# A two-layer sequence model: maxima two pairs ahead, grouped row sums, and value products first in the second layer

**Profile.** How to read it: one execution, slowest core, us unless ns; L and a number is a source line. 1 busy time by engine, 2 the same in 40 slices (tenths; PEclk the granted TensorE clock), 3 DMA queues, 4 the chain that set the end, 5 groups by cost and what they waited for, 6 DMA issues and landing times.

```text
span 1583.2 us, 21231 instructions
## 1 busy us (share of the span) xinstructions
PE 1297.7 (82%) x6420; PEld 679.1 (43%) x6424; DVE 840.2 (53%) x1642; ACT 668.8 (42%) x1296; POOL 501.0 (32%) x493
## 2 busy tenths in 40 slices
PE   5199969996999698898898888988898888716996
PEld 3054544454456344552234522452235422404785
DVE  5077338624862585284557365736565554384340
ACT  2087328644843683154445244524444343001321
POOL 1153215322522350033436044343335243001322
PEclk9599979997999798998999899999999999857998
DMA  7800260044006202000002000200011002200643
GB/s 233 98 1 0 55 67 0 0 76 44 0 0 98 22 1 82 0 0 1 1 1 55 14 14 1 55 14 15 1 34 21 14 28 79 82 0 26 189 137 76
DMA packets 45165, 64.66 MB, mean 41 GB/s; under 512 B 3362, under 2 KB 40050, under 8 KB 44324
## 3 DMA queue, kind: packets, MB, share of 16 engines
q1 hardware_dynamic: 41572, 57.40, 16.9%
q0 software_dynamic: 3520, 6.37, 1.8%
HBM read 51.00 MB, written 12.75 MB: 40 GB/s over the span
## 4 chain that ended last, share of the span: by engine, by line
PE 61%; DVE 12%; issue 12%; ACT 5%; POOL 4%; DMA 3%; SPq 1%; DVEq 0%; ACTq 0%; POOLq 0%
PE PS L369 7%; PE PS L384 6%; PE PS L578 6%; PE PS L558 5%; PE PS L1274 4%; PE PS L941 4%; PE PS L1256 4%; DVE negm L675 3%; PE PS L800 3%; PE PS L882 3%; PE PS L888 3%; PE PS L360 3%; DMA k_stack<-pen_rows 3%; ACT ring L428 2%; PE PS L539 2%
## 5 line engine op out<-in xcount | busy, mean ns | idle before, releaser
L428 ACT ACTIVATE ring<-ring,negmax 128x512 f32<-128x512 f32 x256 | 182.2, 713 | 123.6 <-DVE negmax L457 123.1
L675 DVE TENSOR_REDUCE negm<-PS 128x2 f32<-128x1024 f32 x128 | 156.7, 1224 | 145.7 <-PE PS L539 145.7
L457 DVE CUSTOM_DVE_ANT_0 ring<-PS,kl_stack 128x512 f32<-128x512 f32 x256 | 165.8, 685 | 100.4 <-PE PS L360 97.9
L369 PE MATMUL PS<-ident,ring 128*128 128x128 f32 x1024 | 143.5, 286 | 13.3 <-ACT ring L428 10.9
L369 PEld LDWEIGHTS PS<-ident,ring 128*128 128x128 f32 x1024 | 115.6, 146 | 84.9 <-ACT wq1buf L416 28.6
L726 POOL TENSOR_TENSOR kl_stack<-q_stack 128x1024 f32<-128x1024 f32 x32 | 75.1, 2347 | 207.9 <-ACT q_stack L649 140.0
L360 PE MATMUL PS<-k_stack,q_stack 97*128 (+1 forms) x256 | 77.0, 409 | 71.6 <-DMA k_stack<-pen_rows 68.7
L493 POOL TENSOR_SCALAR kl_stack<-vals,scale_now 128x2048 f32<-128x2048 f32 x64 | 126.3, 1974 | 13.0 <-POOL scale_now L491 13.0
L941 PE MATMUL PS<-wq1buf,hT 128*128 128x512 f32 x256 | 121.3, 602 | 4.5 <-ACT hT L274 4.5
L1037 POOL TENSOR_TENSOR ring<-w0buf,ring 128x512 f16<-128x512 f32 x64 | 74.1, 1158 | 117.6 <-ACT ring L990 117.5
L558 PE MATMUL PS<-ring 64*128 64x512 f16 x768 | 109.7, 393 | 0.6 <-ACT q_stack L649 0.6
(11 more groups left out here) (185 smaller groups left out, 2314.5 us busy)
## 6 DMA issues: line engine op xcount, KB each, us to landing
qk_parts<-ring SPq DMA_DIRECT2D x12, 512.0 KB, 2.9
q_stack<-qk_parts SPq DMA_DIRECT2D x24, 256.0 KB, 14.4
k_stack<-qk_parts SPq DMA_DIRECT2D x24, 256.0 KB, 16.1
q_stack<-inv_sums SPq DMA_DIRECT2D x6, 1024.0 KB, 9.3
q_stack<-in_L_cond_fc1s SPq DMA_DIRECT2D x4, 1024.0 KB, 5.0
q_stack<-in_L_cond_fc2s SPq DMA_DIRECT2D x4, 1024.0 KB, 7.9
k_stack<-in_L_cond_fc1s SPq DMA_DIRECT2D x4, 1024.0 KB, 5.1
k_stack<-in_L_cond_fc2s SPq DMA_DIRECT2D x4, 1024.0 KB, 8.4
```

The source lines that it names most:

```text
L369: mm = nc.tensor.transpose(PS[:, 4 + kt % 2, qq * P:(qq + 1) * P], probs[s.last_slot % 2][:, qq * L + kt * P:qq * L + (kt + 1) * P], ident ...
L428: nc.scalar.activation(p, p, ACT.Exp, bias=negmax[:, s.slot % 2, q:q + 1], scale=-1.0, accum_out=rsum[:, s.slot, q:q + 1]).then_inc(a0["ex ...
L457: nc.vector.tensor_tensor_reduce(probs[par][:, q * L:(q + 1) * L], PS[:, q, :], bias_ring[:, par * RB + q * L:par * RB + (q + 1) * L], -1. ...
L675: nc.vector.tensor_reduce(negm[:, n % 2, :, q], PS[:, 4:6, :], AX.X, ALU.max, negate=True)\
```

**Old kernel.**

| what | value |
|---|---|
| time of the profiled execution, us | 1585.03 |
| its span, us | 1583.2 |
| PE busy | 1297.7 us (82%) |
| DVE busy | 840.2 us (53%) |
| ACT busy | 668.8 us (42%) |
| POOL busy | 501.0 us (32%) |
| L675, one maximum on DVE | 1224 ns |
| L649, one exponential on ACT | 1023 ns |
| L726, one half sum on POOL | 2347 to 2351 ns |

**Task.**

```python
shift = silu(t) @ W_ada.T + b_ada
h = _ln(x, ln1_g, ln1_b) + shift
qkv = (h @ Wqkv.T).reshape(b, n, 3, H, HD)          # H 16, HD 64
q = _ln(qkv[:, :, 0].transpose(0, 2, 1, 3), qn_g, qn_b)
k = _ln(qkv[:, :, 1].transpose(0, 2, 1, 3), kn_g, kn_b)
v = qkv[:, :, 2].transpose(0, 2, 1, 3)
attn = softmax(einsum('bhnd,bhmd->bhnm', q, k) / sqrt(HD))
x = x + einsum('bhnm,bhmd->bhnd', attn, v).transpose(0, 2, 1, 3).reshape(b, n, H * HD) @ Wout.T
gate = softmax(x.reshape(-1, d) @ Wgate.T)
# top 256 tokens of each of 8 experts, their MLP, weighted and added back
```

**Patch.** Maxima: in pair p the products of maximum 3 of pair p + 1 and of maxima 0 to 2 of pair p + 2 are made, and the shift is turned in mid-pair into bank 6, which the value products use as well. Row sums: two pairs share one step; each of its four products fills 32 rows of bank 7 in place of 64. Projections: all eight value products come before the loop over queries and keys, in banks 6 and 0 to 3; GpSimd normalises in the loop's first eight steps; the output projection is made tile by tile among the loop's last turns and the first maxima.

```diff
         def turn_shift_pe(b, p):
+            n = b * PAIRS + p
+            nc.tensor.wait_ge(a1["shift_col"], n + 1)
+            if p == 1:
+                nc.tensor.wait_ge(a1["shift_row"], n)
+            elif p > 1:
+                nc.tensor.wait_ge(a1["raw"], n - 1)
             for q in range(QT):
                 for odd in range(2):
-                    mm = nc.tensor.matmul(PS[odd_rows(odd), 4, q * P:(q + 1) * P], shift_col[:, odd, q, :],
+                    mm = nc.tensor.matmul(PS[odd_rows(odd), 6, q * P:(q + 1) * P], shift_col[:, odd, q, :],
...
         def weigh_pe(b, p, kt):
...
-            if kt == 0 and n > 0:
+            if kt == 0 and p + 1 < PAIRS:
+                nc.tensor.wait_ge(a1["shift_row"], n + 2)
+            elif kt == 0:
                 nc.tensor.wait_ge(a1["raw"], n)
...
-        def sums_pe(b, p):
+        def sum_row(p, odd):
+            return (2 * (p % 2) + odd) * QW
+
+        def sums_pe(b, quad):
+            nc.tensor.wait_ge(a1["part_sum"], b * PAIRS + 2 * quad + 2)
+            where = one_first[:, :] if quad == 0 else one_at[:, QUADS - quad:QUADS - quad + QW]
+            for two in range(2):
+                for odd in range(2):
+                    row = sum_row(two, odd)
+                    mm = nc.tensor.matmul(PS[row:row + QW, 7, :], where, part_sum[two][:, odd, :],
+                                          start=(quad == 0), stop=(quad == QUADS - 1))
             mm.then_inc(a1["sums"], 1)

         def attn1_pe(b):
...
             for p in range(PAIRS):
                 scores_pe(b, p, 0)
                 shift_scores_pe(b, p, 0)
...
                 scores_pe(b, p, 1)
                 shift_scores_pe(b, p, 1)
+                if p + 1 < PAIRS:
+                    max_scores_pe(b, p + 1, 3)
+                if p > 0:
+                    weigh_pe(b, p - 1, 2)
                     weigh_pe(b, p - 1, 3)
+                if p + 2 < PAIRS:
+                    max_scores_pe(b, p + 2, 0)
                 scores_pe(b, p, 2)
                 shift_scores_pe(b, p, 2)
+                if p + 1 < PAIRS:
+                    turn_shift_pe(b, p + 1)
                 scores_pe(b, p, 3)
                 shift_scores_pe(b, p, 3)
+                if p + 2 < PAIRS:
+                    max_scores_pe(b, p + 2, 1)
+                weigh_pe(b, p, 0)
                 weigh_pe(b, p, 1)
+                if p > 0 and p % 2 == 0:
+                    sums_pe(b, p // 2 - 1)
+                if p + 2 < PAIRS:
+                    max_scores_pe(b, p + 2, 2)
...
         def attn1_act(b):
...
                 if p > 0:
                     copy_out(p - 1)
...
+                if p + 1 < PAIRS:
+                    copy_shift(p + 1)
                 exponentials(p, 2)
                 exponentials(p, 3)
-                if p + 1 < PAIRS:
-                    copy_shift(p + 1)
...
         def proj1_pe(b):
...
+            for v in range(2 * QT):
+                values(v)
+                if v == 2 and b > 0:
+                    sums_pe(b - 1, QUADS - 1)
+            for n in range(NS):
+                q = n % QT
+                if n < 4:
+                    nc.tensor.wait_ge(a1["v_sbuf"], b * 2 * QT + (4, 5, 7, 8)[n])
+                if n >= 4:
+                    nc.tensor.wait_ge(p1["qn"], b * NS + n - 3)
...
                 if n >= 3:
+                    turn(n - 3)
...
+                turn(NS - 3)
+                turn(NS - 2)
+                out1_pe(b - 1, 0)
+                turn(NS - 1)
+                out1_pe(b - 1, 1)
+                nc.tensor.wait_ge(p1["lo"], (b + 1) * NS)
+                max_scores_pe(b, 0, 0)
+                out1_pe(b - 1, 2)
+                max_scores_pe(b, 0, 1)
+                out1_pe(b - 1, 3)
+                max_scores_pe(b, 0, 2)
+                tokens_pe(b - 1)
+                max_scores_pe(b, 0, 3)
+                gate_pe(b - 1)
+                max_scores_pe(b, 1, 0)
+                turn_shift_pe(b, 0)
+                max_scores_pe(b, 1, 1)
+                max_scores_pe(b, 1, 2)
...
+        NORM_FROM = 0
...
-                if b > 0 and m >= NS - PAIRS:
-                    normalise_pool(b - 1, m - (NS - PAIRS))
+                if b > 0 and NORM_FROM <= m < NORM_FROM + PAIRS:
+                    normalise_pool(b - 1, m - NORM_FROM)
```

More of the change, by code:

```diff
@@ L109, in cond_seq_kernel @@
         half_sum = [kl32[:, r * 2 * L:(r + 1) * 2 * L].rearrange("p (o l) -> p o l", o=2) for r in (0, 1)]
-        part_sum = kl32[:, 4 * L:6 * L].rearrange("p (o l) -> p o l", o=2)
+        part_sum = [kl32[:, (4 + 2 * r) * L:(6 + 2 * r) * L].rearrange("p (o l) -> p o l", o=2) for r in (0, 1)]
         inv_rows = kl32[:, 4 * L:5 * L]
@@ L116, in cond_seq_kernel @@
         ident16 = sb("ident16", [P, P], fp16)
-        one_at = sb("one_at", [P, HD1 + PAIRS])
-        one_first = sb("one_first", [P, HD1])
+        QUADS, QW = H // 4, P // 4
+        one_at = sb("one_at", [P, QW + QUADS])
+        one_first = sb("one_first", [P, QW])
         oT = obuf[:, 0:JT * L].rearrange("p (j l) -> p j l", j=JT)
@@ L532, in max_scores_pe @@
             n = b * PAIRS + p
-            if q == 0 and n > 0:
-                nc.tensor.wait_ge(a1["shift_row"], n)
             if n * QT + q > 0:
@@ L661, in attn1_act, with maximum_dve, column_dve @@
                     copy_out(p - 1)
-                if b > 0 and p == 1:
+                if b > 0 and p == 3:
                     gate_act(b - 1)
+                if p + 1 < PAIRS:
+                    copy_shift(p + 1)
                 exponentials(p, 2)
                 exponentials(p, 3)
-                if p + 1 < PAIRS:
-                    copy_shift(p + 1)
             copy_out(PAIRS - 1)
-        def attn1_dve(b):
[L672 to L684, removed]
+        def maximum_dve(b, p, q):
+            n = b * PAIRS + p
+            nc.vector.wait_ge(a1["max_scores"], n * QT + q + 1)
+            nc.vector.tensor_reduce(negm[:, n % 2, :, q], PS[:, 4:6, :], AX.X, ALU.max, negate=True)\
+                .then_inc(a1["max"], 1)
+        def column_dve(b, p):
+            n = b * PAIRS + p
+            if n > 0:
+                nc.vector.wait_ge(a1["shift_turned"], n)
+            nc.vector.wait_ge(a1["max"], (n + 1) * QT)
+            nc.vector.tensor_scalar(shift_col[:, :, :, 0], negm[:, n % 2, :, :], 1.0 / SHIFT_UNIT, None, ALU.mult)\
+                .then_inc(a1["shift_col"], 1)
+        def attn1_dve(b):
             def total(p):
@@ L688, in total @@
                 nc.vector.wait_ge(a1["half_sum"], 2 * n + 2)
[L689 to L695, removed]
+                nc.vector.wait_ge(a1["sums"], n // 2)
+                nc.vector.tensor_tensor(part_sum[p % 2], half_sum[0], half_sum[1], ALU.add).then_inc(a1["part_sum"], 1)
             for p in range(PAIRS):
[L697 to L700, removed]
+                if p + 1 < PAIRS:
+                    maximum_dve(b, p + 1, 3)
+                    column_dve(b, p + 1)
                 if p > 0:
                     total(p - 1)
[L703 to L707, removed]
+                if p + 2 < PAIRS:
+                    maximum_dve(b, p + 2, 0)
+                    maximum_dve(b, p + 2, 1)
+                if b > 0 and p == 1:
                     norm_stats_dve(3, b - 1, lambda b, q: xs[:, q, :])
+                if b > 0 and p == 2:
                     gate_shift_dve(b - 1)
-                if b > 0 and p == 1:
+                if b > 0 and p == 3:
                     norm_scale_dve(3, b - 1, lambda b, q: xs[:, q, :])
+                if b > 0 and p == 4:
                     gate_dve(b - 1)
+                if p + 2 < PAIRS:
+                    maximum_dve(b, p + 2, 2)
                 if p == PAIRS - 2 and b + 1 < B:
@@ L727, in attn1_pool @@
                                             ALU.add).then_inc(a1["half_sum"], 1)
-                if b > 0 and p == 0:
+                if b > 0 and p == 1:
                     norm_pool(3, b - 1)
@@ L733, in invert_dve @@
         def invert_dve(b):
-            nc.vector.wait_ge(a1["sums"], (b + 1) * PAIRS)
+            nc.vector.wait_ge(a1["sums"], (b + 1) * QUADS)
             nc.vector.reciprocal(inv_rows, PS[:, 7, :]).then_inc(a1["inv"], 1)
@@ L738, in invert_sp @@
             nc.sync.wait_ge(a1["inv"], b + 1)
-            for odd in range(2):
-                nc.sync.dma_start(inv_dram[odd], inv_rows[odd * HD1:odd * HD1 + PAIRS, :]).then_inc(a1["inv_stored"], 16)
-            nc.sync.wait_ge(a1["inv_stored"], (b + 1) * 32)
+            for two in range(2):
+                for odd in range(2):
+                    row = sum_row(two, odd)
+                    nc.sync.dma_start(inv_dram[odd, two:PAIRS:2, :], inv_rows[row:row + QUADS, :])\
+                        .then_inc(a1["inv_stored"], 16)
+            nc.sync.wait_ge(a1["inv_stored"], (b + 1) * 64)
             for odd in range(2):
@@ L752, in finish1_pe @@
         def finish1_pe(b):
-            sums_pe(b, PAIRS - 1)
+            sums_pe(b, QUADS - 1)
```

(119 more changed lines are left out.)

42 lines of the change are left out of this document (3 added, 39 removed).

**Predicted.** TensorE was taken to set the pace in the second layer's attention, with waits as holes. From 1586 us, 64 for the pairs and 30 for three boundaries, 94 in all, were subtracted: 1492 us, range 1462 to 1530.

**Outcome.** New time over old: 0.9685, so faster.

The changed kernel took 1535.39 us (median of 4, 1534.65 to 1536.6) against 1585.83 us (median of 4) for the kernel before: a ratio of 0.9685, 95% interval [0.9668, 0.9701]. That is faster by 50 us, where 94 were forecast, and outside the forecast's range.

What follows compares the result with a forecast made beforehand.

Steps and rivals of the forecast that it cites:

- About 9.1 us a pair: Second layer's attention: a pair of heads falls from 11.43 to about 9.1 us, no wait above about 0.3 us.
- 32 such pairs, less 10 us, for 64 us: Second layer's attention: 2.3 us saved on each of 32 pairs, 74, less some 10 for first and last pairs and gate.
- the projection loop loses the value products that filled it: Between sequences: a loss set, with three more maxima before the first score, against the gain; net 10 us a boundary.
- 30 us for the ways between sequences: Three boundaries gain 10 us each, as GpSimd normalises early and the output projection alternates with the maxima.
- The way to slower: Chain through shared bank 6 and waits for maxima stretch a pair to 12.0 us: 1604 us; chance of slower 0.05.

**Why the prediction was wrong in size and right in direction.**

**The cause of the gain.** The kernel became 50 us faster because TensorE stopped waiting in two places of the second layer, and because its row sums took about half the time (0.99 us for two pairs, 0.86 for one before). Inside a pair of heads TensorE had waited 1.33 us for VectorE's maxima; in the first sequence it now waits for nothing after pair 0. Pairs 0 to 6 of the four sequences lost 36.6 us together; in the first sequence a pair went from 11.43 us to 8.72 and 9.71 by turns. Between sequences the output projection no longer waits 5.18 us for GpSimd's last block, and the first maxima lie among its tiles: 24.1 us over three ways, each counted from the first score product of pair 7 to that of the next sequence. The first sequence's first score came 10.4 us later and took that much back: 10.4 - 36.6 - 24.1 = -50.3 us, of the 50.4 by which the spans differ. Undoing the parts one by one shows each at work: GpSimd normalising late cost 28 us, the projection in one block 22, the old order of a pair 17, and sums on 64 rows 13. These do not add up to the gain, since a part undone meets what the others have left: with late normalising TensorE waited 8.04 us, longer than the 5.18 before the change.

**What came of the forecast's sum.** It was 64 us for the pairs and 30 for the ways, 94 in all. Measured are 40.7 for the pairs (36.6, and 4.1 from the pairs 7 at the head of the three ways), 20.0 for the rest of the ways, and 10.4 lost at the start of the first sequence.

**About 9.1 us a pair: right for the sequence it was taken from.** The forecast added up TensorE's own products in a pair and found no wait above 0.3 us left. In the first sequence pairs 1 to 4 take 8.72 and 9.71 us by turns, mean 9.2, and their rows carry no idle time. Four sums of 32 columns do run side by side: a step takes 0.99 us, and 1.82 us on 64 rows. (VectorE's work in a pair was put at 5 to 6 us; four maxima, a total and the scaled column come to 6.3, which changes nothing in the sum.)

**32 such pairs, less 10 us, for 64 us: the term that failed most.** 32 pairs at 2.3 us are 73.6; 40.7 came, so some 33 us were lost where the forecast had allowed 10. Three things are in the gap. Pair 0 of each sequence, counted as gaining 2.3, lost 1.7 to 2.2 us, 7.9 in all, which makes 17 us of the gap. It takes 11.6 to 11.8 us, at a granted clock of 0.62 to 0.64 where the kernel before had 0.73 to 0.87 (a group of six score products takes 1.48 us at the lower level and 0.81 later). With four value products held back, pair 0 of the last two sequences had a granted clock of 0.84 and took 9.85 and 9.82 us. Pair 7 has no maxima to wait for and gained 1.4 us, not 2.3 (6.4 us before and 5.0 now from its first score product to its last), and in the last sequence nothing of that reached the end: 5 us of the gap. And in sequences 2 to 4 the norm and the gate of the sequence before, on VectorE, delay maxima that TensorE now needs at once: two pairs take 10.89 and 11.76 us in place of 9.71. With this work moved to pairs 6 and 7 of the last sequence, its pairs 0 to 6 took 66.3 us in place of 70.1, so it costs 3.8 us a sequence, 11 in all. Before the change it lay in VectorE's waits and cost nothing: pairs 1 to 6 took 11.43 us in all four sequences.

**The start of the first sequence: a term that the sum left out.** The forecast named what value products first take away, "the projection loop loses the value products that filled it", but priced it only between sequences. In the first sequence the loop's end now has neither a projection nor values to fill it: TensorE waited 3.53 us for GpSimd's last block, the first maximum began at 725.28 us in place of 718.81, the granted clock stood at 0.50 from 719 to 739 us, and the first score came 10.4 us late. With four of the value products held back for that place, 7.1 us of it went. About the rest, 3.3 us, went when the old order of a pair was put back, where the three maxima of pair 1 do not stand before the first score; runs that share the changed kernel's start scatter there from 735.8 to 737.4 us. In the whole, holding the four back made the kernel 16.9 us faster still, 1518.5 us, against the 43 us by which the forecast missed. That run also let GpSimd normalise four steps later, so what it gained behind the first score, some 9 us, is not shown to be the value products' alone.

**30 us for the ways between sequences: the mechanism was right, the size too big.** They gave 24.1 us, of which 4.1 are pair 7's, so 20.0. Of what the early normalising and the projection among the maxima gain, the three early maxima take back some 4 us a way: with the old order of a pair a way without its pair 7 was 3.6 to 4.4 us shorter. Holding four value products back gained another 1.4 to 2.5 us a way, the later normalising in that run included.

**The way to slower did not come.** The chain of value product, copy-out, turned shift, its copy and the next value product through one shared PSUM bank was to stretch a pair to 12.0 us. In the first sequence TensorE's rows from pair 1 on follow each other without idle time through that chain. The longest later pair, 11.76 us, is long through the gate's work on VectorE.

**What to carry to other kernels.**

Price a new order for every kind of iteration, not for the steady one: first and last, and those that carry work of the stage before, since such work is free only as long as its engine waits anyway. Before taking independent products out of the tail of a stage and putting them first, look at what would then cover the tail's last wait. Here the 7.1 us of value products that were moved ahead had covered GpSimd's last block; without them TensorE waited 3.53 us, and the granted clock behind it was 0.50 where it had been 0.62 and 0.87. Undoing parts one by one from the changed kernel gives their price there, which can be more than they gained: late normalising and the projection in one block cost 28 and 22 us, where the ways they shorten had gained 24 in all.

**What the runs showed of the hardware.**

A small VectorE operation can take as long as the GpSimd operation it meets. In the changed kernel the gate's subtraction on 128x32 elements, 0.19 us in the last sequence, where GpSimd is idle, began just behind a half sum on GpSimd and ended with it:

```profile
1234.81 2.36 POOL L722 TENSOR_TENSOR kl_stack<-q_stack 128x1024 f32<-128x1024 f32 x1 [0.72 <-ACT q_stack L647]
1234.84 2.37 DVE L1122 TENSOR_TENSOR gexp<-logits,gmax 128x32 f32<-128x32 f32 x1
```

It took 2.37 us in all three sequences that have a half sum there. In the kernel before it began 0.15 us behind the end of a half sum and took 0.20 us in the same three. There it overlapped another GpSimd operation, of 1.02 us on 128x4 elements, and was not held up, so not every GpSimd operation does this. One of the norm's four operations on 128x256 elements took 2.45 us beside a half sum of 2.44 in the same way, the other three 0.40 each; before the change too, where VectorE had time to spare. The maxima, which read PSUM, kept their 1.21 to 1.23 us in all 128 instances, 34 of them more than 0.6 us beside GpSimd operations. The Trainium skill, on the page "SBUF — State Buffer", section "SBUF: two separate sides", says that a GpSimd operation and a VectorE operation with two SBUF inputs share a pair of ports under an exclusive lock, and that whichever comes second waits for the whole of the other; the 2.37 us beside GpSimd's 2.36 agree, the 0.20 us beside the 1.02, as the trace records them, do not. So work moved in VectorE's queue can grow more than tenfold by what GpSimd does at that moment.
